# Filtered relu: two channel pairs per step, tiles of full height, ready-made filter bands

## The diff under test

- The step of the filtered relu is a unit of four channels (two pairs, one in each half of the partitions of `image_rows`), 32 units in all. `up_columns` makes rows 0 to 127 as tiles of 128 partitions and stacks the last 32 rows of the four channels in one more tile of 128 partitions; 828 columns for four channels go through relu and clip. `down_rows` takes 59 output rows from the main tile and 5 from the stacked tail, with one product for each.
- The accumulators of `up_rows` and `down_rows` hold one unit each.
- The band matrices come ready-made from the host. VectorE only doubles `up_blocks` and computes the constants, after the first chunk of the scan rather than ahead of it.
- The pooling sums are taken from `outbuf` (row sums of each group) and gathered by one product at the start of the next phase. The filtered relu's block no longer waits for the reads into xpad; the next phase waits for them ahead of its first taps.
- GpSimd clears only xpad's frame; VectorE clears two strips of the accumulator.

```diff
@@ mamba_phase, VectorE
-            dve.wait_ge(later_in, 16 * len(later_loads))
-            prepare_filters(dve)
...
+                    if first and par == 1:
+                        dve.wait_ge(later_in, 16 * len(later_loads))
+                        prepare_filters(dve)
@@ ResamplingFilters.prepare
-        done(dve.tensor_tensor(up_sel[:, :, :], up_sel[:, :, :],
-                               self.fu[:, :].rearrange("p (o k) -> p o k", o=1).broadcast_to([128, BIG, TAPS]), ALU.mult))
-        done(dve.tensor_reduce(self.up_twice[:, :], up_sel[:, :, :], AX.X, ALU.add))
...
-        done(dve.tensor_reduce(downT[0:HALF, :, :].rearrange("p a b -> p (a b)"), down_sel[:, :, :], AX.X, ALU.add))
+        done(dve.tensor_scalar(self.up_blocks[:, :, :], self.up_blocks[:, :, :], 2.0, None, ALU.mult))
         done(dve.tensor_scalar(consts[:, 0:1], self.slope[:, :], -1.0, 1.0, ALU.mult, ALU.add))
...
@@ filtered_relu_phase, TensorE
-                pe.matmul(up_ps[:, 0:BIG], image_rows[:, c:c + 2, :].rearrange("h c w -> h (c w)"),
-                          up_blocks[:, half, :], start=True, stop=True).then_inc(up_done, 1)
+                for half in range(2):
+                    last = pe.matmul(up_ps[:, half, 0:BIG], image_rows[:, 2 * u:2 * u + 2, :].rearrange("h c w -> h (c w)"),
+                                     up_blocks[:, half, :], start=True, stop=True)
...
-                for tile in range(2):
-                    last = pe.matmul(big_ps[0:HALF, q % 2, tile, 0:2 * BIG], rows_up[:, q % 2, tile * HALF:(tile + 1) * HALF],
-                                     up_blocks[:, :, :].rearrange("p c w -> p (c w)"), start=True, stop=True)
+                for half in range(2):
+                    for c in range(2):
+                        pe.matmul(big_ps[:, u % 2, c, half * BIG:(half + 1) * BIG], rows_up[:, u % 2, half, 0:128],
+                                  up_blocks[:, c, :], start=True, stop=True)
+                for half in range(2):
+                    for c in range(2):
+                        q = half * 2 + c
+                        last = pe.matmul(big_ps[32 * q:32 * (q + 1), u % 2, 0, 2 * BIG:3 * BIG],
+                                         rows_up[:, u % 2, half, TAIL_FROM:BIG], up_blocks[:, c, :], start=True, stop=True)
...
-                if r or q >= 2:
-                    pe.wait_ge(rows_down_ready, r * PAIRS + q - 1)
-                for tile in range(2):
-                    for c in range(2):
-                        for k in range(2):
-                            c0 = c * BIG + tile * HALF
-                            col = (tile * 2 + c) * SIDE
-                            last = pe.matmul(down_ps[0:HALF, q % 2, col:col + SIDE], clipped[:, q % 2, k, c0:c0 + HALF],
-                                             downT[:, k, :], start=k == 0, stop=k == 1)
+                if u:
+                    pe.wait_ge(rows_down_ready, u)
+                for k in range(2):
+                    for half in range(2):
+                        for c in range(2):
+                            c0 = half * BIG + k * HALF
+                            pe.matmul(down_ps[0:HALF, k, half * 2 + c, 0:MAIN], clipped[:, u % 2, c, c0:c0 + HALF],
+                                      down_rows_sb[:, :], start=True, stop=True)
+                    c0 = 2 * BIG + k * HALF
+                    last = pe.matmul(down_ps[0:HALF, k, :, MAIN:SIDE], clipped[:, u % 2, 0, c0:c0 + HALF],
+                                     down_tail_sb[:, :, :], start=True, stop=True)
@@ filtered_relu_phase, SyncE and VectorE
-            sp.wait_ge(returned, 16 * GROUPS)
...
-            def sum_channels(r, part):
-                dve.wait_ge(returned, 16 * 2 * (r + 1))
-                rows = slice(r * 2 * PAIRS, (r + 1) * 2 * PAIRS)
-                h0 = PAD + part * (SIDE // SUM_PARTS)
-                dve.tensor_reduce(sum_parts[rows, part:part + 1], xpad[rows, h0:h0 + SIDE // SUM_PARTS, PAD:PAD + SIDE],
-                                  AX.XY, ALU.add).then_inc(summed, 1)
+            def sum_rows(n):
+                dve.wait_ge(out_ready, n + 1)
+                dve.tensor_reduce(row_sums[:, :, n * GROUP:(n + 1) * GROUP], outbuf[:, n % 2, :, :, :], AX.X,
+                                  ALU.add).then_inc(summed, 1)
@@ dynamic_conv_phase
+            pe.matmul(var_ps[0:weights.PAIRS, 0, 0:2], row_sums[:, :, :].rearrange("p a b -> p (a b)"), image_ones[:, :],
+                      start=True, stop=True).then_inc(hid_ps, 1)
...
-            done(dve.tensor_reduce(pooled[:, :], sum_parts[:, :], AX.X, ALU.add))
             dve.wait_ge(hid_ps, 1)
+            done(dve.tensor_copy(pooled[:, :], var_ps[0:weights.PAIRS, 0, 0:2]))
+            dve.wait_ge(hid_ps, 2)
...
+            dve.wait_ge(returned, returns)
```

More of the change, by code:

```diff
@@ L620, in prepare, with filtered_relu_phase @@
         done(dve.tensor_scalar(consts[:, 5:6], consts[:, 4:5], -1.0, None, ALU.mult))
-def filtered_relu_phase(nc, image_rows, filters, out, xpad, sum_parts, later_loads):
+def filtered_relu_phase(nc, image_rows, filters, out, xpad, row_sums, returned, later_loads):
     f32 = mybir.dt.float32
@@ L627, in filtered_relu_phase @@
     SIDE = image_rows.shape[2]
-    IMAGES = 2 * image_rows.shape[1]
+    HALF_IMAGES = image_rows.shape[1]
     PAD = (xpad.shape[1] - SIDE) // 2
[L630 to L637, removed]
+    BIG, HALF, MAIN = filters.big, filters.half, filters.main
+    TAIL_FROM = BIG - 32
+    UNITS = HALF_IMAGES // 2
+    GROUP = 4
+    GROUPS = UNITS // GROUP
+    CHUNKS = 3 * BIG
     with ExitStack() as ctx:
@@ L647, in sem @@
             return ctx.enter_context(nc.semaphore("fr_" + name))
[L649 to L657, removed]
+        up_blocks, consts, gain_sb = filters.up_blocks, filters.consts, filters.gain
+        down_rows_sb, down_tail_sb, down_cols_sb = filters.down_rows, filters.down_tail, filters.down_cols
+        rows_up = sb("rows_up", [128, 2, 2, BIG])
+        negative = sb("negative", [128, 2, 2, CHUNKS])
+        leaky = sb("leaky", [128, 2, 2, CHUNKS])
+        clipped = sb("clipped", [128, 2, 2, CHUNKS])
+        rows_down = sb("rows_down", [HALF, 2, 2, 4, SIDE])
+        outbuf = sb("outbuf", [128, 2, 2, GROUP, SIDE])
+        up_ps = ps("up", [128, 2, 512])
         big_ps = ps("big", [128, 2, 2, 512])
-        down_ps = ps("down", [128, 2, 512])
-        out_ps = ps("out", [128, 512])
+        down_ps = ps("down", [128, 2, 4, SIDE])
+        out_ps = ps("out", [128, 2, GROUP, SIDE])
         later_in, padded, cleared = sem("later_in"), sem("padded"), sem("cleared")
@@ L681, in _ @@
                 sp.wait_ge(out_ready, n + 1)
[L682 to L688, removed]
-            sp.wait_ge(returned, 16 * GROUPS)
+                for half in range(2):
+                    first = half * HALF_IMAGES + n * 2 * GROUP
+                    sp.dma_start(out[first:first + 2 * GROUP, :, :].rearrange("(k c) h w -> (c h) k w", c=2),
+                                 outbuf[:, n % 2, half, :, :]).then_inc(stored[n % 2], 16)
+                sp.wait_ge(stored[n % 2], 2 * 16 * (n // 2 + 1))
+                for half in range(2):
+                    rows = slice(half * HALF_IMAGES + n * 2 * GROUP, half * HALF_IMAGES + (n + 1) * 2 * GROUP)
+                    sp.dma_start(xpad[rows, PAD:PAD + SIDE, PAD:PAD + SIDE], out[rows, :, :]).then_inc(returned, 16)
             sp.wait_ge(later_in, 16 * len(later_loads))
@@ L693, in _ @@
         def _(pool):
-            pool.memset(clipped[:, :, :, :], 0.0).then_inc(cleared, 1)
-            pool.memset(rows_down[:, :, :, :], 0.0).then_inc(cleared, 1)
-            pool.memset(xpad[:, :, :], 0.0).then_inc(padded, 1)
+            WIDE = SIDE + 2 * PAD
+            pool.memset(xpad[:, 0:PAD, :], 0.0).then_inc(padded, 1)
+            pool.memset(xpad[:, PAD + SIDE:WIDE, :], 0.0).then_inc(padded, 1)
+            pool.memset(xpad[:, PAD:PAD + SIDE, 0:PAD], 0.0).then_inc(padded, 1)
+            pool.memset(xpad[:, PAD:PAD + SIDE, PAD + SIDE:WIDE], 0.0).then_inc(padded, 1)
@@ L699, in _ @@
+            pool.wait_ge(padded, 4)
         @block.scalar
         def _(act):
[L702 to L711, removed]
-                               scale=-1.0).then_inc(negative_ready, 1)
@@ L727, in _ @@
[L727 to L741, removed]
@@ new lines, in take_down, with take_out @@
+            def take_down(u):
+                act.wait_ge(down_done, u + 1)
+                if u >= 2:
+                    act.wait_ge(out_done, u - 1)
+                act.activation(rows_down[:, u % 2, :, :, :], down_ps[0:HALF, :, :, :], ACT.Copy).then_inc(rows_down_ready, 1)
+            def take_out(n):
+                act.wait_ge(out_done, (n + 1) * GROUP)
+                if n >= 2:
+                    act.wait_ge(stored[n % 2], 2 * 16 * (n // 2))
+                    act.wait_ge(summed, n - 1)
+                act.activation(outbuf[:, n % 2, :, :, :], out_ps[:, :, :, :], ACT.Copy,
```

(193 more changed lines are left out.)

98 lines of the change are left out of this document (33 added, 65 removed).

## The computation

```python
x = mamba2d(x)                                   # layer 0, 128 channels x 64 x 64
x = x + b[None, :, None, None]                   # layer 1: filtered relu
fu = up_filter * UP                              # 12 taps, UP = DOWN = 2
x = _conv1d(x, fu, axis=2, dilation=UP, pad=(11, 11))     # rows 64 -> 138
x = _conv1d(x, fu, axis=3, dilation=UP, pad=(11, 11))     # columns 64 -> 138
x = jnp.where(x >= 0, x, x * slope) * gain
x = jnp.clip(x, -clamp, clamp)
x = _conv1d(x, down_filter, axis=2, stride=DOWN)          # 138 -> 64
x = _conv1d(x, down_filter, axis=3, stride=DOWN)
pooled = x.mean((2, 3))                          # layer 2: dynamic convolution
hdn = _ln(pooled @ w_fc1.T, ln1_w, ln1_b, axis=-1)
dyn_w = (hdn @ w_fc2.T).reshape(b * c, 1, 5, 5)  # a 5x5 filter for each channel
out = conv(x, dyn_w)                             # then norm, expand, GELU, shrink
...                                              # layer 3: attention
```

## Where the time went without the edit

| | us |
|---|---|
| time, median of 3 (1339.41 to 1340.3) | 1340.28 |
| profiled execution: slowest core, its span | 1346.3 |
| the other cores' spans | 1340.3 to 1346.0 |
| PE / DVE / ACT busy in the span | 1139.4 / 1091.0 / 800.0 |
| stretch 595 to 655 (filtered relu): PE / DVE / ACT busy, of 60 | 60.0 / 31.5 / 30.5 |
| stretch 655 to 763 (filtered relu): PE / DVE / ACT busy, of 108 | 107.3 / 67.5 / 54.2 |
| stretch 763 to 785 (its end, and the start of the next phase), of 22 | 5.9 / 9.6 / 2.2 |

### One profiled run, no edit

One profiled execution on the slowest core, in us unless ns is written; L12 is line 12 of the kernel. 1 busy time (PEld: TensorE's weight loads), 2 busy tenths in 40 slices (PEclk: granted clock), 3 DMA queues, 4 the chain that ended last, 5 costly groups with the idle time before them and its releaser, 6 DMA issues. The chain is left out here.

```text
span 1346.3 us, 18211 instructions; the slowest of 8 cores (1340.3 to 1346.3 us)
## 1 busy us (share of the span) xinstructions
PE 1139.4 (85%) x6394; PEld 597.5 (44%) x6394; DVE 1091.0 (81%) x1236; ACT 800.0 (59%) x1412; POOL 437.2 (32%) x369
## 2 busy tenths in 40 slices
PE   4878887888887857649999679888689999999997
PEld 1333333333333322238888534453344555555553
DVE  2899999999999999725566499853488999999991
ACT  3766666666666665215555303540345999999997
POOL 0466676766667667610000000010541000000000
PEclk9898989998889998969999879977677999999999
DMA  5000000000010001031211250000050000000000
GB/s 136 1 0 9 0 12 5 15 1 16 1 16 0 17 0 16 0 57 17 32 26 25 32 205 0 0 0 1 0 139 2 2 1 9 2 9 1 10 2 9
DMA packets 36619, 27.91 MB, mean 21 GB/s; under 512 B 29795, under 2 KB 32363, under 8 KB 35888
## 3 DMA queue, kind: packets, MB, share of 16 engines
q1 hardware_dynamic: 36528, 26.74, 9.1%
HBM read 16.77 MB, written 5.24 MB: 16 GB/s over the span
## 5 line engine op out<-in xcount | busy, mean ns | idle before, releaser
L192 POOL TENSOR_TENSOR mb_weighted<-mb_states,mb_c_row 128x512 f32<-128x512 f32 x256 | 325.9, 1292 | 161.9 <-DVE mb_states L537 110.5
L1755 DVE TENSOR_REDUCE at_unit_max<-at_shared 128x1 f32<-128x1024 f32 x256 | 295.8, 1213 | 13.9 <-PE at_shared L1635 12.1
L394 PE MATMUL mb_y<-mb_weighted,mb_ident 128*128 128x512 f32 x512 | 268.8, 646 | 22.3 <-DVE mb_skip L488 19.9
L1554 ACT ACTIVATE at_probs<-at_scores 128x512 f16<-128x512 f32 x512 | 274.8, 606 | 21.6 <-PE at_scores L1663 15.0
L260 ACT ACTIVATE mb_decay<-mb_delta,mb_A 128x512 f32<-128x512 f32 x256 | 177.1, 718 | 66.9 <-DVE mb_states L537 64.7
L1663 PE MATMUL at_scores<-at_q_stack,at_k_stack 97*128 97x512 f16 x512 | 186.0, 386 | 0.1
L537 DVE TENSOR_TENSOR_SCAN mb_states<-mb_decay,mb_carry,mb_drive 128x512 f32<-128x512 f32 x128 | 163.1, 1275 | 0.2
L1674 PEld LDWEIGHTS at_out<-at_v_stack,at_probs 128*128 128x128 f16 x2048 | 116.2, 97 | 103.8 <-ACT at_probs L1554 33.9
L1635 PE MATMUL at_shared<-at_k_stack,at_q_stack 96*128 96x512 f16 x512 | 158.5, 393 | 2.7 <-DVE at_unit_max L1755 2.6
L537 DVE TENSOR_TENSOR_SCAN mb_states<-mb_decay,mb_carry,mb_b 128x512 f32<-128x512 f32 x128 | 160.5, 1254 | 0.0
L394 PEld LDWEIGHTS mb_y<-mb_weighted,mb_ident 128*128 128x128 f32 x512 | 103.9, 206 | 122.8 <-issue 64.2
(11 more groups left out here) (211 smaller groups left out, 1495.6 us busy)
## 6 DMA issues: line engine op xcount, KB each, us to landing
at_k_stack<-at_k_parts SPq DMA_DIRECT2D x24, 128.0 KB, 2.4
x<-mb_outbuf SPq DMA_DIRECT2D x8, 256.0 KB, 2.7
image<-x SPq DMA_DIRECT2D x16, 128.0 KB
x<-fr_outbuf SPq DMA_DIRECT2D x8, 256.0 KB, 2.6
dk_xpad<-x SPq DMA_DIRECT2D x8, 256.0 KB, 5.2
ak_sin<-in_sin_table SPq DMA_DIRECT2D x1, 2048.0 KB, 10.6
ak_cos<-in_cos_table SPq DMA_DIRECT2D x1, 2048.0 KB, 16.2
mb_x<-in_x SPq DMA_DIRECT2D x1, 1792.0 KB, 15.3
```

Source lines behind the costliest of these rows:

```text
L192: pool.tensor_tensor(weighted[:, n % 2, dt, :], states[:, dt, n, :], c_sb[:, n % 2, :], ALU.mult).then_inc(weighted_ready, 1)
L394: pe.matmul(y_ps[:, dt, :], ident_sb[:, :], weighted[:, n % 2, dt, :], start=n == 0, stop=n == STATES - 1).then_inc(summed, 1)
L1554: last = act.activation(probs[:, g % PROBS, j * T:(j + 1) * T], bank, ACT.Exp)
L1755: dve.tensor_reduce(unit_max[:, blk % 2, q_tile, span:span + 1], shared[:, bank, :], AX.X, ALU.max).then_inc(freed[bank], 1)
```

## A guess before measuring

VectorE was taken to bound the path into the scan, TensorE's columns the filtered relu, and a serial chain the end. Gains 8.5 + 14 - 2 + 7 = 27.5 us, some lost to joints, gave 1314 us, between 1304 and 1325.

## Measured

Change in run time: -3.8%.

The kernel went from 1339.85 us (median of 4, 1337.57 to 1340.3) to 1288.5 us (1286.14 to 1289.39), a ratio of 0.9618 with a 95% interval of 0.9604 to 0.9631: 51 us faster, about twice what was forecast and outside the range of 1304 to 1325.

A forecast was written before the change was run, and what follows sets the result against it.

The forecast's parts named there:

- The step that failed: Filtered relu, TensorE: sixteen `fr_big` instructions of 138 columns per four channels take 1.9 to 2.3 us, against 1.86 before.
- filling and draining: Filtered relu: units twice as large cost about 3 us, less 1 us since ScalarE no longer waits for cleared tiles.
- The danger that the forecast named: Filtered relu tails: products filling 32 output partitions do not overlap, near 0.4 us each, about 1383 us; slower given 0.05.
- `fr_down`: Filtered relu, TensorE: twenty instructions instead of 32 for four channels, 1.25 us instead of 2.00.
- Single accumulators: Filtered relu: they should not bind, as ScalarE and VectorE need near 2 us of a 4.9 us unit.
- The start: VectorE's path into the scan: tap products and sums go, 10.0 us; constants and doubling stay; gain 8.5 us.
- The doubling pass: VectorE, now inside the scan: one pass of about 0.35 us, costing in full.
- the constants: VectorE: they stay, 1.15 us, now inside the scan where VectorE is the limit, costing in full.
- The end: Last `fr_outbuf` to first tap: dynamic filter's chain runs beside the read, block ends about 4 us after; gain 7 us.
- the large term: Filtered relu, TensorE's columns: 0.3 to 0.7 us less for each of 32 units, 10 to 22 us, taken as 14.

The follow-up runs named there:

- run 396: Kernel after the change, four tail products written to two quarters of the output partitions in turn instead of four; three executions took 1339.16 to 1366.89 us, no ratio taken.

## Review

### Why the prediction was wrong

The main cause of the measured outcome is TensorE's work in the filtered relu: for a unit of four channels it fell from 5.32 to 4.13 us, 38 us over 32 units, of a total of 51. TensorE had no waits in the steady part of this stage before, and has none after, so its records set the pace. More than half of these 38 us, 0.69 us a unit or 22 us, come from an overlap that was left out of the forecast: the four narrow products for the stacked tails run side by side.

- **The step that failed.** The forecast priced the sixteen `fr_big` records of a unit (the products of `up_columns`, 138 columns each) at 1.9 to 2.3 us, one after another, and took 14 us for the stage, less 2 us for filling and draining. The eight full-height ones took 1.04 us, as priced. The eight for the stacked tails took 0.37 us: they fill 32 output partitions each, in four different quarters, and run side by side. With all four tails written to one quarter the same eight took 1.06 us, the sixteen 2.10, the unit 4.82 us (the forecast had 4.9), and the kernel was 20.6 us slower. That is nearly the whole miss of 25 us; the stage fell by 38.5 us where 12 had been forecast. The Trainium skill (TensorE: Matmul & The Clock Gate, Part 3) states that products placed at different groups of 32 output partitions run concurrently, and measured 2.38 times for three of them; here four brought 1.06 to 0.37 us, 2.9 times.
- **The danger that the forecast named**, a kernel of about 1383 us, had the right place and the wrong sign: that these narrow products would each cost their whole record, near 0.4 us. Paid singly a record costs 0.13 us, and side by side 0.046. The danger is real in another form. With each tail placed behind its full-height product, nothing else changed, the kernel lost 52 us and stood level with the one before (ratio 1.0006).
- **`fr_down`** was forecast at 1.25 us a unit instead of 2.00 and took 1.27: right in sum, with a little luck, since one price of 0.0625 us was put for all twenty records and those of 59 columns took 0.067, those of 20 columns 0.05. It gives 23 us, of which the full-height and tail products, had they been paid in full, would have taken 8 back (2.10 against 1.86 us).
- **Filling and draining** were forecast to cost 2 us net. The stage outside its steady units took 6.1 us before (176.4 less 64 x 2.66) and 5.7 after (137.9 less 32 x 4.13): no loss. This small term missed.
- **Single accumulators** (one unit each for `up_rows` and `down_rows`) were forecast not to bind. Right: TensorE's rows show no wait in the steady units.
- **The start** was forecast at -10.0 + 1.5 us. The wait before the scan fell by 9.3 us. The scan grew by 2.0 us on the four cores of this execution that had no lower clock in it, and by as much in the experiments, which kept this part; with the other four cores the median is 3.2. That is 7.3 us net instead of 8.5: right in kind, a little too large. The doubling pass had been priced at 0.35 us and the constants at 1.15. On 34 of the 40 cores in the five traces with this code the doubling took 0.29 us, and one operation on a single column, done in 0.16 us before the change, took 0.73, ending with a multiplication of GpSimd; all together 2.0 us. On the other six, the slowest profiled core among them, the doubling itself took 1.42 us and all together 2.6. So the term lacked what VectorE loses beside GpSimd, 0.6 or 1.1 us.
- **The end** was forecast at -7 us and gave 7.0. The filtered relu's block ended 4.6 us after the last `fr_outbuf` (forecast 4), and the chain that computes the dynamic filter from the sums took 7.1 us (forecast 7.5). With the wait for the reads put back in front of the chain the kernel lost 6.3 us, so the overlap with the read is what pays, and not the shorter sums.

So the terms for the start and the end held roughly, the 2 us for filling and draining did not appear, and the large term was read as a sum of columns where it was one for the wide products only.

### What to carry to other kernels

Where a product has as few as 32 weight columns, look at where its output lands and at what stands beside it in the order: four of them in different quarters of the output partitions, directly behind one another, cost here little more than a third of their price, and the same four scattered among wide products cost more than their price. When a kernel hands over from one phase to the next through a transfer, ask which value the next phase needs first; here taking that value from the buffer on chip let a 7 us chain run under the read. Compare stages, and not only spans: two stages that nothing touched differed by 11 us because of the granted clock of the two profiled executions.

### What the runs showed of the hardware

- Narrow f32 products of 138 columns and 32 weight columns: eight records took 1.06 us in one quarter of the output partitions, 0.60 in two, 0.37 in four.
- Changing between products of 128 and of 32 weight columns cost about 0.16 us a time, worked out from six further changes and 0.94 us a unit. The three values above, 1.06, 0.60 and 0.37, fit 0.14 us and 0.92 us divided by the number of quarters; this is an estimate from them.
- A third granted clock, 0.81, came in stretches that summed to 111 to 146 us on some cores or all (in one run 396 to 423 on four), at different places in different executions of comparable kernels, and on two cores of a die without the other two. Records of 592 ns took 698 ns in it; from the first tap to the end passed 563 to 568 us instead of 550 to 556.
- VectorE's doubling of 276 columns in place and a multiplication of GpSimd meet in the same moment of the scan. On 34 of 40 cores the doubling took 0.29 us, GpSimd's operation up to 1.43 us instead of 1.27, and VectorE's next operation on two inputs, a single column, 0.73 us instead of 0.16, ending with GpSimd's. On six cores the doubling took 1.42 us and GpSimd's operation 1.27. SBUF — State Buffer in the Trainium skill (SBUF: two separate sides) says that the two engines take turns on a shared pair of ports for certain forms of operation, and that the first holds it for the whole instruction; the lengths of the rows agree with that, and no run here tests it.
